# One attention and FFN block on one core: integer weights kept exact in the query, key and value projections, their work spread over the group, and a new order on ScalarE

**Trace summary.** How to read it: one execution, slowest core, us unless ns; L and a number is a source line. 1 busy time by engine, 2 the same in 40 slices (tenths; PEclk the granted TensorE clock), 3 DMA queues, 4 the chain that set the end, 5 groups by cost and what they waited for, 6 DMA issues and landing times. The chain is left out here.

```text
span 1382.4 us, 19348 instructions
## 1 busy us (share of the span) xinstructions
PE 1287.6 (93%) x7480; PEld 1083.9 (78%) x7480; DVE 834.9 (60%) x1427; ACT 684.2 (49%) x1464; POOL 315.5 (23%) x244
## 2 busy tenths in 40 slices
PE   2899999999999999999999999999999799889998
PEld 1678877888788878887888788887888587768786
DVE  6566646764676558555756576647655865564444
ACT  2566445654565456544745474637463454323221
POOL 2333212321232013211411141204220223130200
PEclk9999999999999999999999999999999899899999
DMA  5211101210021002100210022002112210112222
GB/s 201 77 46 62 46 1 42 67 46 1 17 92 31 16 16 78 45 16 16 74 49 17 1 77 62 16 1 77 46 31 77 77 31 0 55 57 70 68 72 93
DMA packets 34554, 67.96 MB, mean 49 GB/s; under 512 B 3744, under 2 KB 4000, under 8 KB 34464
## 3 DMA queue, kind: packets, MB, share of 16 engines
q1 hardware_dynamic: 34464, 66.73, 15.3%
HBM read 64.62 MB, written 2.10 MB: 48 GB/s over the span
## 5 line engine op out<-in xcount | busy, mean ns | idle before, releaser
L526 ACT CAST pT_hi<-ps 128x512 fp32r<-128x512 f32 (+3 forms) x384 | 172.6, 485 | 188.1 <-PE ps L953 186.6
L689 DVE TENSOR_TENSOR pT_lo<-ps,pT_hi 128x512 fp32r<-128x512 f32 (+3 forms) x384 | 200.7, 550 | 52.1 <-ACT pT_hi L526 51.2
L598 ACT ACTIVATE probs<-ps,neg_max 128x256 f32<-128x256 f32 (+7 forms) x256 | 192.8, 753 | 25.2 <-DVE neg_max L852 25.1
L979 PE MATMUL ps<-pT_hi,v_hi 128*128 128x256 f32 x640 | 191.8, 300 | 5.6 <-DVE pT_lo L689 4.7
L852 DVE TENSOR_REDUCE neg_max<-ps 128x1 f32<-128x256 f32 (+7 forms) x256 | 190.1, 743 | 3.8 <-PE ps L943 3.3
L980 PE MATMUL ps<-pT_lo,v_hi 128*128 128x256 f32 x640 | 181.5, 284 | 0.0
L981 PE MATMUL ps<-pT_hi,v_lo 128*128 128x256 f32 x640 | 181.4, 283 | 0.0
L953 PE MATMUL ps<-ident,probs 128*128 128x128 f32 x1152 | 170.4, 275 | 11.2 <-DVE pT_lo L689 10.7
L449 POOL TENSOR_TENSOR roped<-gates 128x512 f32<-128x512 f32 x64 | 83.0, 1297 | 425.3 <-DVE gates L653 425.3
L939 PE MATMUL ps<-kT_hi,qT_hi 128*128 128x512 f32 (+2 forms) x384 | 155.5, 405 | 20.5 <-ACT probs L598 17.3
L953 PEld LDWEIGHTS ps<-ident,probs 128*128 128x128 f32 x1152 | 139.0, 141 | 38.9 <-issue 7.9
(11 more groups left out here) (190 smaller groups left out, 2711.3 us busy)
## 6 DMA issues: line engine op xcount, KB each, us to landing
w_int<-in_wjobs SPq DMA_DIRECT2D x80, 256.0 KB, 2.6
w_scale<-in_sjobs SPq DMA_DIRECT2D x80, 256.0 KB, 3.3
raw<-in_ffn SPq DMA_DIRECT2D x28, 384.0 KB, 3.1
pT_hi_place<-in_x SPq DMA_DIRECT2D x3, 1024.0 KB, 5.8
out<-acc SPq DMA_DIRECT2D x8, 256.0 KB, 3.0
ctx_hi_place<-in_wmod SPq DMA_DIRECT2D x1, 1024.0 KB, 8.0
ctx_lo_place<-in_wmod SPq DMA_DIRECT2D x1, 1024.0 KB, 10.2
wk_hi_place<-in_wmod SPq DMA_DIRECT2D x4, 256.0 KB, 2.8
```

The costliest lines, as they stand in the source:

```text
L526: act.copy(turned_parts(n, j0, nj)[0], chunk(bank_of("T", c), nj)).then_inc(turn_hi, 1)
L598: act.activation(probs[:, n % 2, 0:width], SCORES[n % 2][:, 0:width], ACT.Exp, bias=neg_max[:, n % 2:n % 2 + 1], scale=-1.0, accum_out=row ...
L689: dve.tensor_tensor(lo, chunk(bank_of("T", c), nj), f32(hi), ALU.subtract).then_inc(turn_lo, 1)
L979: pe.matmul(CTX[:, c], v_hi[:, j, :], pT_hi[:, at, c], start=(j == 0), stop=False)
```

**Starting point.**

| quantity | before |
|---|---|
| median time (3 runs: 1382.96 to 1385.25) | 1383.31 us |
| time of the profiled execution | 1384.34 us |
| its span | 1382.4 us |
| granted TensorE clock, mean | 0.988 |
| TensorE (PE) busy | 1287.6 us, 93% |
| TensorE weight loads (PEld) busy | 1083.9 us, 78% |
| VectorE (DVE) busy | 834.9 us, 60% |
| ScalarE (ACT) busy | 684.2 us, 49% |
| GpSimd (POOL) busy | 315.5 us, 23% |

**Task.**

```python
GS, ZERO = 128, 8.0
def _dequant_matmul(x, qw, scales):
    w = (qw.astype(jnp.float32) - ZERO) * jnp.repeat(scales, GS, axis=0)
    return x @ w
...
q = _dequant_matmul(hidden_states, qw_q, scales_q)   # (1024, 512) @ (512, 4096)
k = _dequant_matmul(hidden_states, qw_k, scales_k)   # (1024, 512) @ (512, 1024)
v = _dequant_matmul(hidden_states, qw_v, scales_v)
q, k = _apply_rope(q, cos, sin), _apply_rope(k, cos, sin)
scores = jnp.einsum('bhqd,bhkd->bhqk', q, k) / math.sqrt(HD)
scores = jnp.where(causal, scores, finfo.min)
attn = jax.nn.softmax(scores, axis=-1)
ctx = jnp.einsum('bhqk,bhkd->bhqd', attn, v)
return _dequant_matmul(ctx, qw_o, scales_o)
...
h = _layernorm(x) * (1 + ca) + sa
x = x + ga * attention(h)
h = _layernorm(x) * (1 + cb) + sb
x = x + gb * ((silu(h @ W_gate.T) * (h @ W_up.T)) @ W_down.T)
```

**Modification.** The weights of queries, keys and values are no longer multiplied by their scales. GpSimd makes `q - 8` from the loaded integers, which one rounded operand holds exactly, so there is no remainder of these weights; a product with them takes two matmuls instead of three. Each block of 128 input rows is summed by itself into a PSUM bank (a "quarter"), and the scale is applied on the way out: ScalarE writes the first quarter times its scale column to SBUF, and VectorE adds the other three, one multiply-add over 128x512 each. The scale columns are made once at the start by transposes. One quarter of a query projection goes with every tile, three units ahead; one quarter of the next group's keys and values goes with every tile of the first four units, in spare banks of the scores. The output weights are dequantised as before. Half of the rotary work and the query's remainder move from VectorE to GpSimd. On ScalarE the exponential of tile n is put ahead of the roundings of tile n-2. Scores 640 wide take two chunks of 320 columns instead of 512 and 256. The start loads the modulation weights ahead of the tokens.

```diff
@@ projections, PE @@
-            def projected(out, w_hi, w_lo, b, tiles=range(KT)):
-                c = slice(b * QB, (b + 1) * QB)
-                for kt in tiles:
-                    pe.matmul(out, w_hi[:, kt, :], hT_hi[:, kt, c], start=(kt == 0), stop=False)
-                    pe.matmul(out, w_hi[:, kt, :], hT_lo[:, kt, c], start=False, stop=False)
-                    mm = pe.matmul(out, w_lo[:, kt, :], hT_hi[:, kt, c], start=False, stop=(kt == KT - 1))
-                return mm
+            def quarter(out, w, b, kt, done):
+                c = half_columns(b)
+                pe.matmul(out, w[:, kt, :], hT_hi[:, kt, c], start=True, stop=False)
+                pe.matmul(out, w[:, kt, :], hT_lo[:, kt, c], start=False, stop=True).then_inc(done, 1)
...
@@ order of a tile, PE @@
+            for n in range(NT):
+                g, u, t, unit = place(n)
+                boundary = n % TILES == TILES - 1
+                if not boundary:
+                    scores(n + 1)
+                w = unit + AHEAD_Q
+                if w < NU:
...
+                        wait_q_part(pe, (n - 1) // TPB + AHEAD_Q, (n - 1) % TPB)
+                    wait_weight(pe, (w // UNITS, "Q", w % HPG))
+                    quarter(PROJ, wq[w % HPG], w % UNITS // HPG, t, q_quarter)
+                if u < HPG and g + 1 < NKV:
...
+                    quarter(KV_BANK[t % 2], (wk, wv)[u // NB], u % NB, t, kv_quarter)
+                if t in (1, 3) and unit:
+                    times_v(unit - 1, t // 2)
...
@@ scales, ACT and DVE @@
+            def q_first_part(w, bank):
...
+                act.activation(q_raw[:, w % 2, :], bank, ACT.Copy, scale=q_scale(w, 0)).then_inc(q_first, 1)
+            def q_sum(w, kt, bank):
+                dve.wait_ge(q_quarter, w * KT + kt + 1)
+                wait_q_part(dve, w, kt - 1)
+                dve.scalar_tensor_tensor(out=q_raw[:, w % 2, :], in0=bank, scalar=q_scale(w, kt), in1=q_raw[:, w % 2, :],
+                                         op0=ALU.mult, op1=ALU.add).then_inc(q_sums, 1)
...
@@ weights, POOL @@
+                pool.tensor_scalar(w[:, :, :].rearrange("p t n -> p (t n)"), w_int[:, slot, :], -ZERO, None,
+                                   ALU.add).then_inc(w_cast, 1)
...
@@ order of a tile, ACT @@
-                        if n >= 2:
-                            turn(g, n - 2)
...
-                        act.activation(probs[:, n % 2, 0:width], SCORES[n % 2][:, 0:width], ACT.Exp, ...
+                if n >= 2:
+                    act.wait_ge(turn_ready, CHUNKS_UPTO[n - 1])
+                exponential(n)
+                if n >= 2:
+                    turn(n - 2)
```

More of the change, by code:

```diff
@@ L150, in chunks_of @@
-def chunks_of(n):
[L152 to L161, removed]
-    uses = []
[L164 to L171, removed]
+NU, NT = NKV * UNITS, NKV * TILES
@@ new lines, with first_tile, chunks_upto @@
+AHEAD_Q = 3
+NQ, NO = HPG, HPG
+def first_tile(n):
+    return n // (HPG * TPB) % 2 * TPB + n % TPB
+def chunks_of(n):
+    width = first_tile(n) + 1
+    return [(TPB * k, min(TPB, width - TPB * k)) for k in range((width + TPB - 1) // TPB)]
+def chunks_upto(n):
+    return sum(len(chunks_of(k)) for k in range(n))
+CHUNKS_UPTO = [0]
+for _n in range(NT):
+    CHUNKS_UPTO.append(CHUNKS_UPTO[-1] + len(chunks_of(_n)))
+OUT_EARLY = ((1, 3), (2, 1), (2, 3), (3, 1))
+OUT_LATE = ((6, 0), (6, 1), (6, 3), (7, 1))
@@ new lines, in all_outs, with all_turns @@
+def all_outs():
+    outs = []
+    for n in range(NT):
+        g, at = n // TILES, (n // TPB % UNITS, n % TPB)
+        if g and at in OUT_EARLY:
+            outs.append((n, TPB + OUT_EARLY.index(at)))
+        if at in OUT_LATE:
+            outs.append((n, OUT_LATE.index(at)))
+    return outs
+OUTS = all_outs()
+def all_turns():
+    uses = []
+    for n in range(NT):
+        unit, t = n // TPB, n % TPB
+        if unit % UNITS == 0 and t == 3:
+            uses += [("V", unit // UNITS, h) for h in range(NB)]
+        if t == 1 and unit:
+            uses.append(("R", unit - 1, 0))
+        if n:
+            uses += [("T", n - 1, c) for c in range(len(chunks_of(n - 1)))]
+    return uses + [("T", NT - 1, 0), ("T", NT - 1, 1), ("R", NU - 1, 0)]
@@ new lines, with all_jobs @@
+TURNS = {use: k for k, use in enumerate(all_turns())}
+TURN_LIST = all_turns()
+def all_jobs():
+    jobs = [(0, "K", 0), (0, "Q", 0), (0, "V", 0)] + [(0, "Q", h) for h in range(1, HPG)] + [(1, "K", 0), (1, "V", 0)]
+    for g in range(NKV):
+        jobs += [x for u in range(UNITS) for x in jobs_at(g, u)]
+    return jobs
+JOBS_AT = {2: (("Q", 0), ("K", 0)), 3: (("Q", 1),), 4: (("O", 0), ("O", 1)), 5: (("O", 2), ("O", 3)),
+           6: (("Q", 2), ("V", 0)), 7: (("Q", 3),)}
+LATER = {"Q": 1, "K": 2, "V": 2, "O": 0}
@@ L353, in chunk, with place, split_scores @@
[L353 to L358 removed]
+        block = ctx.enter_context(nc.Block())
+        def place(n):
+            return n // TILES, n // TPB % UNITS, n % TPB, n // TPB
+        def split_scores(n):
+            width = (first_tile(n) + 1) * P
+            if width <= 512:
+                return [(0, max(width, NSMALL))], width
+            if width == 640:
+                return [(0, 320), (320, 640)], 320
+            return [(0, 512), (512, width)], 512
@@ new lines, in outs_upto, with split_slots @@
+        def outs_upto(n):
+            return sum(1 for k, _ in OUTS if k <= n)
+        def split_slots(n):
+            g, u, t, unit = place(n)
+            at = {(3, 2): 0, (3, 3): 1, (4, 1): 2, (5, 1): 3, (7, 2): 4, (7, 3): 5}.get((u, t))
+            if at is not None:
+                return [g * UNITS + at]
+            if g and (u, t) == (0, 1):
+                return [g * UNITS - 2]
+            if g and (u, t) == (1, 1):
+                return [g * UNITS - 1]
+            return []
@@ L435, in _ @@
-            for g in range(NKV):
-                body(g, g == 0, g == NKV - 1)
+            sp.dma_start(cosT[:, :], cos_dram).then_inc(tables_loaded, 16)
+            sp.dma_start(sinT[:, :], sin_dram).then_inc(tables_loaded, 16)
+            late = JOBS_LIST.index((NKV - 1, "O", 2))
+            for number in range(2, late):
+                load_job(number)
+            sp.wait_ge(kv_quarter, NKV * 2 * NB * KT)
+            sp.wait_ge(w_lo_done, NO * (NKV - 1))
+            for kt in range(KT):
+                load_mod2(0, kt)
@@ new lines, in _ @@
+            for j in range(1, len(MOD2)):
+                for kt in range(KT):
+                    sp.wait_ge(mod2_sums, (j - 1) * KT + kt + 1)
+                    load_mod2(j, kt)
+            for number in range(late, len(JOBS_LIST)):
+                load_job(number)
+            sp.wait_ge(mod2_steps, 13)
+            sp.wait_ge(q_quarter, NU * KT)
+            for i in range(TPB):
+                sp.dma_start(x_first[i][:, :], x_dram[i * P:(i + 1) * P, :]).then_inc(x_first_loaded, 16)
@@ L438, in _ @@
+            sp.wait_ge(ctx_ready, NU)
+            load_x(1, x_again)
+            for s in range(2):
+                sp.dma_start(raw[:, s, :], ffn_dram[s]).then_inc(raw_loaded[s], 16)
         @block.gpsimd
@@ new lines, in k_add, with q_sin_part @@
+            def k_add(g, half):
+                i = g * NB + half
+                pool.wait_ge(k_sin, i + 1)
+                pool.wait_ge(k_cos, i + 1)
+                pool.tensor_tensor(k_raw[:, half, :], k_raw[:, half, :], sined, ALU.add).then_inc(k_roped, 1)
+            def q_sin_part(w, k_before):
+                pool.wait_ge(q_swapped, w + 1)
+                if k_before:
+                    pool.wait_ge(k_roped, k_before)
+                if w:
+                    pool.wait_ge(q_roped, w)
+                pool.tensor_tensor(sined, swapped[:, :], sinT[:, q_columns(w)], ALU.mult).then_inc(q_sin, 1)
@@ new lines, in _ @@
+            q_sin_part(1, 2)
+            q_add(1)
+            pool.memset(acc[:, :, :], 0.0).then_inc(acc_zeroed, 1)
+            cast(JOBS_LIST[6])
+            cast(JOBS_LIST[7])
+            for n in range(NT):
+                g, u, t, unit = place(n)
+                if t == 1 and unit + 1 < NU:
+                    q_lo_part(unit + 1)
+                if t == 1 and u in (2, 3) and g + 1 < NKV:
+                    pool.wait_ge(q_roped, unit + 2)
+                    k_sin_part(g + 1, u - 2)
+                    k_add(g + 1, u - 2)
+                for w in split_slots(n):
+                    ctx_lo_part(w)
+                jobs = jobs_at(g, u)
+                if 1 <= t <= len(jobs):
+                    job = jobs[t - 1]
+                    if job[1] == "O":
+                        wo_lo_part(job)
+                    else:
+                        cast(job)
+                if t == 3 and unit + 2 < NU:
+                    k_before = (g + 1) * NB if u < 2 else (min(g + 1, NKV - 1) + 1) * NB - (1 if u == 2 and g + 1 < NKV else 0)
+                    q_sin_part(unit + 2, k_before)
+                    q_add(unit + 2)
+                if g == NKV - 1:
```

(241 more changed lines are left out.)

1168 lines of the change are left out of this document (528 added, 640 removed).

**Forecast.** The prediction took TensorE, busy 1287.6 of 1382.4 us, as the bound. It summed 1383 - 84 (matmuls) - 3 (chunks) - 10 (boundary and start) + 5 (new waits) = 1291 us, range 1262 to 1330.

**Outcome.** Change in run time: +4.1%.

| | before | after |
|---|---|---|
| median time, us | 1383.4 | 1441.2 (1439.78 to 1443.09, 4 runs) |
| ratio to before, 95% interval | 1 | 1.0413 (1.0397 to 1.0430) |
| span of the profiled execution, us | 1382.4 | 1441.3 |
| TensorE busy / not busy, us | 1287.6 / 94.8 | 1245.3 / 196.0 |
| granted TensorE clock, mean | 0.988 | 0.964 |

"Not busy" is the span less the busy time. TensorE lost 42.3 us of work and gained 101.2 us of idle time; the difference is the 58.9 us by which the span grew.

What follows compares the result with a forecast made beforehand.

Steps and rivals of the forecast that it cites:

- Spreading keys and values removes the boundary work and some waits: At group ends: spreading keys and values over the group, with earlier modulation loads at the start, saves 10 us for both.
- New waits, about 5 us in all: First four units of a group, narrow tiles each carrying a quarter of both kinds: new waits add about 5 us.
- VectorE is busy for 73% on average: In an attention group shrinking from 141 to about 130 us, VectorE is 73% busy, not the bound on average.
- The way to the other side: Quarters drained by VectorE: TensorE stands 0.45 us at each of 256 tiles, losing 115 us, about 1405; slower had chance 0.07.
- VectorE's added work: Per group: 36 multiply-adds add 25 us; fewer dequantisations and query remainders, less rotary work leave +6 us on 89.
- The removed matmuls: Query, key and value projections: 384 third matmuls, listed at 152.1 us, times overlap factor 0.555, hold TensorE about 84 us.
- as long as no other engine takes its place: Whole change: condition under which what leaves TensorE, taken as the bound, also leaves the time.
- the 3 us for narrower chunks: Scores at width 640: narrower chunks save some 3 us more.

**Why the prediction was wrong.**

The prediction was 1291 us (1262 to 1330), faster; the measured time was 1441.2 us, slower by 58.

- **The main cause is the order of work on two in-order engines.** With the roundings put back ahead of the exponential on ScalarE, and nothing else changed, the kernel took 1390.0 us, 51.2 less. With the next group's key remainders moved behind the query's scaled sum on VectorE it took 1418.4 us, 22.8 less. With both it took 1366.3 us, 74.9 less, and was faster than before (ratio 0.9865, 0.9851 to 0.9880). The order costs more than the whole slowdown of 57.8 us.
- **The step that failed first: the exponential's move was not priced at all.** The change puts a tile's exponential on ScalarE ahead of the roundings of the tile two before, and the prediction named no term for it. A tile's exponential waits for the transposes of the tile two before, because the buffer of probabilities is double, so it can't run much sooner than the roundings can. Put in front, it delays the rounding by about 1 us, then the remainder, then the bank in which TensorE wants to transpose. TensorE's waits in transposes for that were 47.0 us in the changed kernel and 7.6 with the roundings first.
- **"Spreading keys and values removes the boundary work and some waits" failed at the boundary, the last tile of a group.** Their matmuls did leave it, but the keys' remainders stayed, now ahead of a sum on which TensorE's single projection bank hangs: 4.95 us of standing in each of seven groups, with the clock at its lower level (0.50) for 6.8 us behind it. Moving them saved 22.8 us, not the 58 that the wait and the clock together suggested: the waits in transposes grew by 9.3 us. Even with both orders changed TensorE stands there for 2.7 us in each of seven groups. Of the prediction's 10 us for this and for earlier loads at the start, the start gave 2.0: its first wait got 7.3 us shorter, but attention began only 2.0 us sooner.
- **"New waits, about 5 us in all" was mis-sized by a factor of twenty.** TensorE's idle time grew by 101 us. The prediction looked for these waits in the first four units of a group, where VectorE gets two sums per tile; in the group shown, idle time grew there by 4.5 us, and by 8.3 us in the last four units. That VectorE is busy for 73% on average says nothing of a chain that must pass ScalarE, VectorE and a bank within one short section of TensorE.
- **The way to the other side was named, and was part of it.** Draining every quarter before the next enters its bank was priced at 115 us, if all tiles stood 0.45 us. With VectorE's scaled sums narrowed from 512 to 32 columns, and nothing else changed, the kernel took 1391.1 us, 50.1 less, and with both orders changed the same cut again gave 50.6 (1366.3 to 1315.8). So the full width of the sums costs 50 us, real but less than half of the 115, and less than the slowdown.
- **VectorE's added work was mis-sized: +95 us, where +6 in each of eight groups was said.** Sums took 0.741 us for 0.689, 15 us over 288 of them, and products with the cosine from SBUF 1.176 for 0.689, 31 us over 64. That is 46 of the 47 us that were missing.
- **The removed matmuls, credited with 84 us by their share of TensorE's busy time, measured 42** when 384 matmuls were put back into the kernel with both orders changed. TensorE's busy time then grew by 66.8 us, and 26.2 of these fell into time in which it stood idle anyway. As work the credit was close: with the sums narrowed as well, TensorE was busy for 77.7 us less than before the change (1287.6 to 1209.9). As time it failed: what leaves TensorE leaves the time "as long as no other engine takes its place", and VectorE took it. That each matmul is worth 0.22 us where TensorE never waits was not tried, and neither were the 3 us for narrower chunks, which no row shows.

Of the 150 us between forecast and result, 75 are the two orders and 51 the width of the sums, each by a run. No run takes the last 25 apart. The trace of the kernel with both orders and narrow sums tells where they lie: busy time fell by 77.7 us where 87 were taken out, and idle time rose by 9.6 us (94.8 to 104.4) where it was to fall by 5. Of that idle time 22.4 us stand at the ends of seven groups.

**What to carry to other kernels.**

Before crediting work taken off the busiest engine, walk the loop of one tile through all the engines in their program order, and ask of each instruction that moves forward: what now stands behind it, and which buffer does that hold? In an in-order stream, an operation that waits for another engine must not stand ahead of one that is ready and frees a bank; and a consumer whose output releases a scarce buffer goes before one whose output is wanted later. When matmuls are traded for drains (work that empties a PSUM bank) on another engine, and TensorE has to wait for them, price the removed ones as worth less than their share of the busy time, and the drains at their position in the queue, not only by their sum.

**What the runs showed of the hardware that was not expected.**

VectorE took longer over instructions with two operands in SBUF while GpSimd worked. The durations of the cosine product in the changed kernel (times are the least, the median and the largest, in ns):

```profile
L770 DVE TENSOR_TENSOR gates<-q_raw,cosT x64: 680/1097/1686, 41.7 to 1197.3; 128x512 f32<-128x512 f32 x64
```

The one instance without GpSimd work beside it took 680 ns. Of the 63 others two took 682 and 686 and the rest 724 to 1686; the mean of all is 1176. The dequantisation of output weights, both operands in SBUF too, took 682 ns in the mean alone and 1054 to 1797 in the 15 instances that ran beside GpSimd for over 0.3 us. Instructions that read one operand from PSUM did not suffer: remainders of 128x512 took 687 ns in the mean, as before (684). With 64 cosine products at 1176 instead of 689 ns, VectorE pays 31 us, for work on GpSimd that this change has raised from 315.5 to 551.6 us; what that costs the kernel was not tried. The Trainium skill, GPSIMD Engine Reference, section 1 (Specifications), says that GpSimd shares its SBUF interfaces with VectorE and contends with VectorE instructions that have two SBUF inputs; the trace agrees.

VectorE started no later instruction while the keys' remainders waited: it stood for 2.60 us with a scaled sum ready behind them. The Trainium skill, TensorE: Matmul & The Clock Gate, section "Architectural detail: the array is 16× 32×32, not 1× 128×128", says that ScalarE and VectorE take their queues strictly in order; for VectorE the trace agrees, by those 2.60 us.

The clock's share of the boundary's price was smaller than estimated. In the changed kernel the granted clock was at its lower level (0.50) for 6.8 us behind each of the seven waits of 4.95 us; with the keys' remainders moved, it was so for 3.4 us at five of the seven. TensorE's busy time fell by 10.4 us, where 24 had been put on the clock.
